# Second FFN product of an eight-core transformer layer: residual in two half-chunk buffers, merged weights in two buffers

### Which function is being tuned?

```python
xn = layernorm(x)
g  = mean_over_tokens(relu(xn @ gate_w1.T + gate_b1) @ gate_w2.T + gate_b2)   # 8 numbers per sequence
mW1 = W1 + sum_e g[e] * TW1[e]        # 4096 x 1024, and mb1 alike
mW2 = W2 + sum_e g[e] * TW2[e]        # 1024 x 4096, and mb2 alike
u   = gelu(xn @ mW1.T + mb1)
out = x + attention(xn) @ wo + u @ mW2.T + mb2
```

### What was edited?

The residual of the first seven chunks went through two buffers of 128x512 f32 (256 KB), each stored and reloaded in turn in every step m. Now it goes through two buffers of 128x1024 f32 (512 KB), the first and the second half of a chunk. ScalarE's queue stores the first half after two evacuations and the second after four, and then reloads both with the halves of the next chunk. The second buffer lies where the third tile of merged second weights was, so these tiles rotate over two instead of three, and the merge of group k (from k = 2 on) waits for TensorE to be done with group k - 2.

```diff
-    xo = cb[:, 0:2048].bitcast(F32)
-    m2 = [m1[8], m1[7], m1[6]]
+    m2 = [m1[8], m1[7]]
+    xo = [cb[:, 0:2048].bitcast(F32), zf(130, 1024)]
...
-                        mm = tensor.matmul(ps, m2v[k % 3][:, ft, :],
+                        mm = tensor.matmul(ps, m2v[k % 2][:, ft, :],
...
-            if e == 7 and g == 18:
-                vector.wait_ge(t_f1, 128)
-            if e == 7 and g >= 19:
-                q = g - 19
+            if e == 7 and g >= 18:
+                q = g - 18
                 if q % 2 == 0:
                     vector.wait_ge(t_m2, q // 2 + 1)
                 else:
                     vector.wait_ge(t_o, 4 * (q // 2) + 4)
-            dst = acc if e < 7 else (m1[g % SLOTS] if g < 16 else m2[(g - 16) % 3])
+            dst = acc if e < 7 else (m1[g % SLOTS] if g < 16 else m2[(g - 16) % 2])
...
             if c < 7:
-                vector.wait_ge(d_xo[m % 2], 16 * (m // 2 + 1))
-                dst = xo[:, (m % 2) * 512:(m % 2 + 1) * 512]
+                vector.wait_ge(d_xo[tb // 2], 16 * (c + 1))
+                dst = xo[tb // 2][:, (tb % 2) * 512:(tb % 2 + 1) * 512]
...
-        for m in range(2):
-            scalar.dma_start(out=xo[:, m * 512:(m + 1) * 512],
-                             in_=ap["xoT"][0][:, m * 512:(m + 1) * 512]).then_inc(d_xo[m], 16)
-        for m in range(28):
-            c, tb, par = m // 4, m % 4, m % 2
-            scalar.wait_ge(v_ev, m + 1)
-            scalar.dma_start(out=ap["out"][c * 128:(c + 1) * 128, tb * 512:(tb + 1) * 512],
-                             in_=xo[:, par * 512:(par + 1) * 512]).then_inc(d_out[par], 16)
-            if m + 2 < 28:
-                c2, t2 = (m + 2) // 4, (m + 2) % 4
-                scalar.wait_ge(d_out[par], 16 * (m // 2 + 1))
-                scalar.dma_start(out=xo[:, par * 512:(par + 1) * 512],
-                                 in_=ap["xoT"][c2][:, t2 * 512:(t2 + 1) * 512]).then_inc(d_xo[par], 16)
+        for hf in range(2):
+            scalar.dma_start(out=xo[hf], in_=ap["xoT"][0][:, hf * 1024:(hf + 1) * 1024]
+                             ).then_inc(d_xo[hf], 16)
+        for c in range(7):
+            for hf in range(2):
+                scalar.wait_ge(v_ev, 4 * c + 2 * hf + 2)
+                scalar.dma_start(out=ap["out"][c * 128:(c + 1) * 128, hf * 1024:(hf + 1) * 1024],
+                                 in_=xo[hf]).then_inc(d_out[hf], 16)
+            if c < 6:
+                for hf in range(2):
+                    scalar.wait_ge(d_out[hf], 16 * (c + 1))
+                    scalar.dma_start(out=xo[hf], in_=ap["xoT"][c + 1][:, hf * 1024:(hf + 1) * 1024]
+                                     ).then_inc(d_xo[hf], 16)
```

More of the change, by code:

```diff
@@ L764, in scalar_prog @@
                              in_=slot(NITEM)[:, tb * 512:(tb + 1) * 512]).then_inc(d_o7, 16)
-        scalar.wait_ge(d_out[0], 16 * 14)
-        scalar.wait_ge(d_out[1], 16 * 14)
+        scalar.wait_ge(d_out[0], 16 * 7)
+        scalar.wait_ge(d_out[1], 16 * 7)
         scalar.wait_ge(d_o7, 64)
```

### Where does the old version spend its time?

One profiled execution on the slowest core, in us unless ns is written; L12 is line 12 of the kernel. 1 busy time (PEld: TensorE's weight loads), 2 busy tenths in 40 slices (PEclk: granted clock), 3 DMA queues, 4 the chain that ended last, 5 costly groups with the idle time before them and its releaser, 6 DMA issues.

```text
span 1280.8 us, 15233 instructions; the slowest of 8 cores (1246.8 to 1280.8 us)
## 1 busy us (share of the span) xinstructions
PE 940.2 (73%) x5362; PEld 519.4 (41%) x5362; DVE 800.1 (62%) x680; ACT 366.7 (29%) x945; POOL 19.5 (2%) x34
## 2 busy tenths in 40 slices
PE   2869999988888885999999945547454636556474
PEld 1434448777676662444444412223221212222232
DVE  5536109998998998666666536566464646565462
ACT  2545544666666664333434200000000000000000
POOL 1000000000000000000000000000000000000000
PEclk9988888899999996999999967878676877778777
DMA  9994207998988899999999999989798989989792
GB/s 255 231 223 156 84 1 234 298 310 277 300 303 299 283 309 322 329 328 330 339 328 333 319 320 330 318 257 324 234 340 271 325 275 335 305 294 323 239 345 101
DMA packets 57098, 356.33 MB, mean 278 GB/s; under 512 B 6368, under 2 KB 6528, under 8 KB 17472
## 3 DMA queue, kind: packets, MB, share of 16 engines
q1 hardware_dynamic: 43920, 319.84, 75.0%
q0 software_dynamic: 4144, 18.88, 6.8%
q10 hardware_dynamic: 8960, 16.66, 4.8%
HBM read 353.25 MB, written 12.58 MB: 286 GB/s over the span
## 4 chain that ended last, share of the span: by engine, by line
DMA 60%; DVE 19%; PE 11%; issue 7%; ACT 3%; DVEq 0%; ACTq 0%; SPq 0%
DMA ring_s<-ws 39%; DMA out<-cb_s 12%; DVE acc_s L453 10%; PE bank L259 7%; DMA ring_s<-x 5%; DVE Z_s L548 3%; DVE Z_s L453 3%; DMA cb_s<-xoT 3%; PE bank L280 2%; ACT Z_s L682 1%; PE bank L414 1%; DVE lnst_s L464 1%; PE bank L236 0%; DVE cb_s L583 0%; DVE nmax_s L527 0%
## 5 line engine op out<-in xcount | busy, mean ns | idle before, releaser
L453 DVE SCALAR_TENSOR_TENSOR acc_s<-ring_s,gbc_s,acc_s 128x2048 f32<-128x2048 f32 x192 | 451.2, 2350 | 155.3 <-DMA ring_s<-ws 150.8
L414 PE MATMUL bank<-Z_s 128*128 128x512 bf16 x1024 | 253.1, 413 | 226.9 <-DVE Z_s L453 226.0
L414 PEld LDWEIGHTS bank<-Z_s 128*128 128x128 bf16 x1024 | 106.0, 105 | 374.0 <-issue 273.9
L398 PE MATMUL bank<-xnT_s,Z_s 128*128 128x512 bf16 x1024 | 222.8, 381 | 0.0
L398 PEld LDWEIGHTS bank<-xnT_s,Z_s 128*128 128x128 bf16 x1024 | 100.5, 98 | 121.9 <-issue 2.2
L280 PE MATMUL bank<-xnT_s,Z_s 128*128 128x208 bf16 (+3 forms) x1280 | 131.9, 267 | 1.0 <-ACT Z_s L661 0.9
L280 PEld LDWEIGHTS bank<-xnT_s,Z_s 128*128 128x128 bf16 x1280 | 124.6, 103 | 3.4 <-issue 1.6
L744 ACT ACTIVATE Z_s<-bank,cf_s 128x512 bf16<-128x512 f32 x128 | 87.8, 687 | 130.9 <-PE bank L398 130.9
L453 DVE SCALAR_TENSOR_TENSOR acc_s<-ring_s,gbc_s 128x2048 f32<-128x2048 f32 x32 | 75.2, 2351 | 62.3 <-DMA ring_s<-ws 61.5
L453 DVE SCALAR_TENSOR_TENSOR Z_s<-ring_s,gbc_s,acc_s 128x2048 bf16<-128x2048 f32 x32 | 75.1, 2348 | 11.6 <-DMA ring_s<-ws 9.3
L583 DVE SCALAR_TENSOR_TENSOR cb_s<-bank,cf_s,cb_s 128x512 f32<-128x512 f32 x28 | 20.3, 747 | 94.8 <-DMA cb_s<-xoT 94.8
(11 more groups left out here) (60 smaller groups left out, 528.5 us busy)
## 6 DMA issues: line engine op xcount, KB each, us to landing
ring_s<-ws SPq DMA_DIRECT2D x288, 1024.0 KB, 9.9
ring_s<-x SPq DMA_DIRECT2D x16, 1024.0 KB, 12.6
cb_s<-xoT ACTq DMA_DIRECT2D x28, 256.0 KB, 7.8
out<-cb_s ACTq DMA_DIRECT2D x28, 256.0 KB, 7.7
xnT_s<-yd POOLq DMA_DIRECT2D x1, 4096.0 KB, 24.1
yd<-Z_s POOLq DMA_DIRECT2D x9, 416.0 KB, 6.8
Z_s<-gw POOLq DMA_DIRECT2D x8, 256.0 KB, 27.4
Z_s<-wq POOLq DMA_DIRECT2D x1, 2048.0 KB, 55.1
```

The lines of the kernel that those rows point to most:

```text
L398: mm = tensor.matmul(bank[(n + 4) % 8], m1v[g % SLOTS][:, kt, ft * 128:(ft + 1) * 128], xnT3[:, kt, WIN + tb * 512:WIN + (tb + 1) * 512], ...
L414: mm = tensor.matmul(ps, m2v[k % 3][:, ft, :], u[:, 16 * half + ft, tb * 512:(tb + 1) * 512], start=(half == 0 and ft == 0), stop=(half == ...
L453: vector.scalar_tensor_tensor(dst, slot(k), gbc[:, e:e + 1], slot(k - 1) if e == 0 else acc, op0=ALU.mult, op1=ALU.add).then_inc(v_mg, 1)
```

### How long did it take before?

| | us |
|---|---|
| median of 3 runs (lowest, highest) | 1272.15 (1271.34, 1274.28) |
| profiled execution, its own time | 1282.4 |
| its span on the slowest core, core 7 | 1280.8 |
| spans of the 8 cores | 1246.8 to 1280.8 |
| busy on core 7: PE, DVE, ACT | 940.2, 800.1, 366.7 |
| bytes moved on core 7 | 356.33 MB, mean 278 GB/s |

### What did the forecast say?

The prediction took the weight stream to bound the kernel where the change acts. From 1272 us it took 36 (40 us of idle DMA time, less 4 for mixed-in stores), giving 1236 us, range 1226 to 1253.

### What happened to the run time?

Change in run time: -3.0%.

| | before | after |
|---|---|---|
| median, us (lowest to highest) | 1271.74 (1264.08 to 1274.28), 4 runs | 1232.51 (1232.24 to 1232.53), 4 runs |
| spans of the 8 cores in the profiled execution | 1246.8 to 1280.8 | 1212.1 to 1230.9 |
| packets of ScalarE's queue (residual and `out`) | 8960 | 4928 |

The ratio is 0.9701, with a 95% interval of 0.967 to 0.9732: 39.2 us less, at 1232.5 us against the 1236 that was forecast. In some executions the cores of one die show a lower granted clock and the kernel takes longer; the ratios and their intervals leave those executions out, so a ratio can differ a little from the quotient of two medians.

The account below looks back on a forecast made before the run.

Parts of the forecast that it names:

- the serial store, store and reload: In each chunk, between evacuations e = 2 and e = 6: 9.36, 13.83 and 6.42 us, about 31 with issue; VectorE's wait should vanish.
- the idle part of the DMA engines: From 806.9 to 1258.3 us, idle DMA time is the gain: about 0.09 of 451 us, 40 us.
- the same bytes remain: In the weight stream with its stores, the change leaves the bytes moved unchanged; no us were given for it.
- The 4 us taken off: In the weight stream, mixing in stores may hold the rate a little under 333 GB/s: 4 us less gain.
- The third weight tile: In merged second weights, not missed: a tile is free for over 60 us, a group's matmuls take under 25.
- The strongest way to slower: At merge e = 7, low clock: waiting for matmuls loses 3.5 us in 14 groups, 49 us, 1285 us; slower 0.03.
- The milder rival: With all eight cores streaming without pause, memory gives each less; half the gain stays, 1254 us; no chance of its own.
- The ring absorbs most: At VectorE's residual waits, the four ring slots absorb most of the 94.8 us, so these are not the gain.

Follow-up runs that it names:

- short waits: The kernel after with the first half's reload held until merge e = 0 of the group before its evacuation is done: 1245.41 us, 0.978 of the kernel before.

### Why was the prediction right?

The forecast was 1236 us, from 1226 to 1253; 1232.5 us was measured.

**The main cause.** The gain is VectorE's wait for the residual, which starved the stream of weight blocks. Before, VectorE waited 97.6 us for reloads (mean of the eight cores), and after it does not wait for them at all. Between the first and the last of the evacuations concerned the mean rose from 300.4 to 326.8 GB/s, and that stretch fell from 446.4 to 406.6 us, 39.8 us, while the times ahead of it and behind it moved by 1.9 and 0.2 us. The strongest evidence is the wait put back with everything else of the change in place. With the reload of the first half issued late, VectorE waited 63.9 us and the stretch took 435.1 us; with it two merges earlier, 33.6 us and 421.2 us. With stores and reloads both late it was 96.2 us and 433.8 us. So neither the wider transfers nor the two weight tiles, which all three kept, made most of the gain.

**What the change moved off the path.** The prediction said that the serial store, store and reload between the evacuations at e = 2 and at e = 6 would vanish, since a reload is now issued tens of us ahead. It did: on the slowest core of the kernel after, a reload issued at 820.0 us has its evacuation at 867.8 us, and reloads of that buffer land in 15.3 us (median).

**The size of the gain.** The prediction took not VectorE's 94.8 us on core 7 but the idle part of the DMA engines, 0.09 of 451 us, 40 us. On the mean of eight cores the idle part was about 37 us before, (1 - 0.916) x 446.4, and 2.5 us after: some 35 us of the 39.8. This step held. The other 4 to 5 us are busy time that left the stretch, and the sum had no term for it ("the same bytes remain"): about 1.2 MB less is moved between its two ends, 3.7 us at 327 GB/s. That the 40 us fit so closely is partly luck: the idle part that stayed and the bytes that left the stretch nearly cancel.

**The 4 us taken off,** for a stream that also carries the stores, were not needed: without them the sum is 1272 - 40 = 1232 us. The idle part was counted alone, and the busy part of before already held the stores: per us of busy time the engines moved 300.4 / 0.916 = 328 GB/s before and 326.8 / 0.994 = 329 after.

**The size of the transfers** was not in the sum: the residual now moves in 512 KB transfers instead of 256 KB. With the transfers split back the stretch took 411.6 us, 5.0 more, and the kernel 1238.15 us. By the whole times this is not told from zero, as the two kernels did not run beside each other and the intervals of their ratios overlap.

The Trainium skill (DMA: Bandwidth & Descriptors, Bandwidth) measures more GB/s for larger transfers, 138 at 64 KB and 341 at 1 MB, for loads on one core. The 5.0 us of the split transfers agree in sign; their size is not derived from it.

**The third weight tile** was called unneeded, as a group's matmuls take under 25 us and a tile is free for over 60. With two tiles alone the kernel before took 1273.85 us, 1.001 of its time (0.9968 to 1.0053), and in the stretch of the kernel after TensorE waits 160.2 us for merged weights and VectorE never for TensorE. The strongest way to slower, TensorE drifting behind with two tiles at a low granted clock, did not occur. The mean clock of the stretch on the slowest core was 0.82 of full speed after and 0.77 before, and with two tiles alone, at 0.78, VectorE did not wait for a matmul in the stretch either.

**The milder rival,** less for each core when all eight stream without a pause, would have left half the gain. It did not come either. On the mean of eight cores the stretch after runs at 326.8 GB/s, 3% below the 336 of the first product, but per us of busy time no slower than before.

The Trainium skill (HBM Reference, Specifications (TRN2)) gives about 358 GB/s for each core with both cores of a pair streaming. No stretch here reached it as a mean; that of the kernel after held 326.8. For 8 us in which VectorE stood still for a reload issued late, one core was at 398.

**Where the reasons were too simple.** "The ring absorbs most" is right as a ratio and wrong as a rule. Of 97.6 us waited, about 35 were lost (the stretch of before against that of after with 256 KB transfers, 446.4 - 411.6). But waits of 5.6 us in the mean, one in each of six chunks, well under what four blocks of 1 MB take at 327 GB/s (12.8 us), still cost 0.43 us for every us waited. What stays open is why a us of wait costs 0.43 and 0.45 with the reload alone in it, 0.36 in the kernel before, and 0.28 where two stores and a reload run in it.

### What carries over to other kernels?

In a kernel that is bound by a stream, look for every wait in the engine that frees the stream's buffers, also for small side transfers that carry few bytes: here a store and a reload in series, 2 of every 20 MB, held the stream back by about 35 us. Give the side data enough buffer that its reload is issued well ahead (here 48 us, in a period of some 65), and take the room from a buffer whose consumer always waits for its producer. Size the gain neither by the waited time nor by the busy share alone: with short waits the share fell by less than 0.01 and the rate by 3.5%. By rate, the rate that the stream reaches together with its side transfers has to go in: 446.4 x (1 - 300.4 / 326.8) is 36 us, while the 333 GB/s of the first product would have given 44.

### What did the runs show of the hardware?

- The DMA engines' busy share hides a loss of rate. With short waits the share was 0.99 and the rate 315.1 GB/s, without them 0.996 and 326.5 GB/s for the same transfers, and in a single window of 4 us the share was 1.07 at 240 GB/s. A share over 1 says that this count is rough in short windows.
- The two cores of a pair (0 and 1, 2 and 3, and so on) came out unlike with the reload issued two merges earlier: one waited 27 to 29 us for the residual and the other 38 to 41, in all four pairs. The one with the longer wait was the later by 7 to 11 us at the first evacuation. What couples them was not tested.
- Before, the cores that began the stretch latest also had the longest ones: core 7 began last (806.9 us) with 451.4 us, and core 2 among the first (781.5 us) with 442.6. After, they did not: core 0 began last (804.9 us) with 402.6 us and core 2 first (782.7 us) with 407.2. The spread of the spans fell from 34.0 to 18.8 us in these two executions. In 30 further executions of the kernel before it was 15.5 to 41.9 us, with a median of 24.5; in nine of ten of the kernel after it was 11.7 to 20.4, in the tenth 30.7. Why is not shown.
